# Projecting x instead of the normalised y: a second, features-first copy of x in a pre-norm attention and FFN block

### Which function is being tuned?

```python
x = x + attn(layernorm(x)); x = x + ffn(layernorm(x))
# attn(y)
Q, K, V = relu(y Wq^T + bq) * decay, relu(y Wk^T + bk) * decay, y Wv^T + bv
KV, Ksum = K^T V (per head), K.sum(tokens)
Z = 1 / (Q . Ksum + eps)
attn = ((Q KV) * Z) Wo^T + bo
# ffn(y), each weight w replaced by clip(round(w / s), -1, 1) * s, s = mean|w|
ffn = (silu(y Wu^T) * (y Wg^T)) Wd^T
```

### What was edited?

The host gives x a second time with features first (`xT`, 2 MB more to load). TensorE takes the column means of Wk and Wq with a product, and VectorE subtracts them from the weights. K and Q are then projected from raw xT, and the eviction multiplies by rstd and adds the bias. The decay factor of K moves to the ReLUs on ScalarE. The turns of y and the splits of yT are gone; splits of xT take their place (GpSimd for batches 1 to 3). y itself stays, because K^T y uses it. For batches 2 and 3 K and Q come from one product 512 columns wide for each token tile: tiles 0 and 1 are made around step 5 of the FFN two batches ahead, tiles 2 and 3 in the next batch's FFN, one after each of the first two `up_gate` steps. The prologue is reordered on all engines, and the order of the loads with it. The diff, cut to its core:

```diff
--- before.py
+++ after.py
...
+def tokens_last(x):
+
+    return x.reshape(BATCHES, P, T, DH, P).transpose(0, 4, 3, 2, 1).reshape(BATCHES, P, DH, SEQ)
+
+
...
+            sp.dma_start(wkq_raw[:, :, 0:D], wkq[:, :, 0:D]).then_inc(wk_in, 16)
+            sp.dma_start(wkq_raw[:, :, D:2 * D], wkq[:, :, D:2 * D]).then_inc(wq_in, 16)
             load_x(0, 0, x0_in[0])
             load_x(0, 1, x0_in[1])
-            sp.dma_start(wkq_raw[:], wkq[:]).then_inc(wkq_in, 16)
+            for d in range(DH):
+                sp.dma_start(xT_raw[:, 0, d], xT[0][:, d]).then_inc(xT0_in[d], 16)
+            sp.dma_start(bias_all[:, B_K:B_O], bias[B_K:B_O].partition_broadcast(P)).then_inc(bkq_in, 16)
             sp.dma_start(cst[:], const[:]).then_inc(cst_in, 16)
-            sp.dma_start(bias_all[:], bias.partition_broadcast(P)).then_inc(bias_in, 16)
+            sp.dma_start(bias_all[:, B_O:B_END], bias[B_O:B_END].partition_broadcast(P)).then_inc(bo_in, 16)
             sp.dma_start(wu_raw[:], w_up[:]).then_inc(ffn_in[0], 16)
+            sp.dma_start(wvo_raw[:], wvo[:]).then_inc(wvo_in, 16)
+            sp.dma_start(wg_raw[:], w_gate[:]).then_inc(ffn_in[1], 16)
+            load_batch_T(1)
             load_batch(1)
-            sp.dma_start(wg_raw[:], w_gate[:]).then_inc(ffn_in[1], 16)
-            sp.dma_start(wvo_raw[:], wvo[:]).then_inc(wvo_in, 16)
             sp.dma_start(wd_raw[:], w_down[:]).then_inc(ffn_in[2], 16)
             for b in range(2, BATCHES):
+                load_batch_T(b)
                 load_batch(b)
             for b in range(LAST):
...
+            def low_of_weight(n):
+
+                c = part(n)
+                pool.wait_ge(s_w_hi, n + 1)
+                nc.gpsimd.tensor_tensor(w_lo[:, :, c], wkq_raw[:, :, c], w_hi[:, :, c].bitcast(F32),
+                                        ALU.subtract).then_inc(s_w_lo, 1)
+
+            def low_of_xT(b):
+                pool.wait_ge(s_xT_hi, b * DH + DH)
...
                 nc.gpsimd.tensor_tensor(hid_lo[:, i], hid[:, i], hid_hi[:, i], ALU.subtract).then_inc(s_hid_lo, 1)
+            low_of_weight(0)
             pool.wait_ge(filled, 1)
             rstd_and_shift(0)
-
-            pool.wait_ge(cst_in, 16)
-            pool.wait_ge(bias_in, 16)
-            pool.wait_ge(s_y, 2)
-            for t in range(T):
-                last = nc.gpsimd.tensor_scalar(decayed_bk[:, t], bk_all, decay[:, t:t + 1], 0.0, ALU.mult, ALU.add)
-            last.then_inc(bk_decayed, 1)
+            low_of_weight(1)
+            pool.wait_ge(bo_in, 16)
+            x_and_bias(0)
+            low_of_k(0)
             low_of_y(0)
-            low_of_k(0)
+            round_weight(0, wu_raw)
+            round_weight(1, wg_raw)
+            low_of_xT(1)
             rstd_and_shift(1)
-            round_weight(0, wu_raw)
-            x_and_bias(0)
-            round_weight(1, wg_raw)
             rstd(var2, rstd2, s_var2, s_rstd2, 0)
-            low_of_y(1)
             def ffn_and_attention(b):
                 low_of_hidden(0, b)
-                if b == 0:
-                    low_of_k(1)
+                low_of_y(b + 1)
                 low_of_hidden(1, b)
-                if b:
-                    low_of_y(b + 1)
+                low_of_k(b + 1)
                 low_of_hidden(2, b)
-                if b:
-                    low_of_k(b + 1)
                 x_and_bias(b + 1)
                 low_of_hidden(3, b)
                 if b + 2 <= LAST:
+                    low_of_xT(b + 2)
+                low_of_hidden(4, b)
+                if b + 2 <= LAST:
                     rstd_and_shift(b + 2)
-                low_of_hidden(4, b)
                 low_of_hidden(5, b)
                 rstd(var2, rstd2, s_var2, s_rstd2, b + 1)
                 low_of_hidden(7, b)
...
-                    act.wait_ge(s_qps, b * 2)
-                for h in range(DH):
-                    act.wait_ge(s_yT, b * DH + h + 1)
-                    nc.scalar.copy(yT_hi[:, h], yT_ps[b][h][:]).then_inc(s_yT_hi, 1)
+            def high_of_weight(n):
+                c = part(n)
+                act.wait_ge(s_wc, n + 1)
+                nc.scalar.copy(w_hi[:, :, c], wkq_raw[:, :, c]).then_inc(s_w_hi, 1)
+
+            def high_of_xT(b):
+
...
+                    act.wait_ge(xT_in[b - 1], 16)
+                    if b <= 2:
+                        act.wait_ge(s_qps, b * 2)
...
             def high_of_k(b):
...
-                    nc.scalar.activation(k_hi[:, t], k[:, t], ACT.Relu).then_inc(s_k_hi, 1)
-                    nc.scalar.activation(k[:, t], k[:, t], ACT.Relu).then_inc(s_k_relu, 1)
+                    wait_k(act, b, j)
+                    for t in range(2 * j, 2 * j + 2):
+                        last = nc.scalar.activation(k_hi[:, t], k[:, t], ACT.Relu, scale=decay[:, t:t + 1])
+                    last.then_inc(s_k_hi, 1)
+                    for t in range(2 * j, 2 * j + 2):
+                        last = nc.scalar.activation(k[:, t], k[:, t], ACT.Relu, scale=decay[:, t:t + 1])
+                    last.then_inc(s_k_relu, 1)
             def copy_ksum(b):
...
             act.wait_ge(warm_zeroed, 1)
             nc.scalar.activation(silu_first[:], minus_half[:, 0:1], ACT.Silu)
-            act.wait_ge(wkq_in, 16)
-            high_of_weight(0, wk_raw, wkT_hi)
-            high_of_weight(1, wq_raw, wqT_hi)
-            high_of_yT(0)
+            high_of_weight(0)
+            high_of_xT(0)
+            high_of_weight(1)
+            act.wait_ge(cst_in, 16)
+            high_of_k(0)
             high_of_y(0)
+            copy_ksum(0)
             sum_abs(0, wu_raw)
-            high_of_k(0)
+            copy_kxT(0)
             sum_abs(1, wg_raw)
-            copy_ksum(0)
-            norm1(1)
-            copy_kxT(0)
             sign_weight(0, quT)
             high_of_qz(0)
             high_of_m(0)
-            high_of_yT(1)
+            high_of_xT(1)
+            sign_weight(1, qgT)
             sum_abs(2, wd_raw)
-            high_of_y(1)
-            sign_weight(1, qgT)
+            norm1(1)
             sign_weight(2, qdT)
             high_of_y2T(0)
             act.wait_ge(up_scaled, 1)
             for b in range(LAST):
                 silu_of_up(0, b)
+                high_of_y(b + 1)
                 silu_of_up(1, b)
                 high_of_hidden(0, b)
-                if b == 0:
-                    high_of_k(1)
-                else:
-                    high_of_yT(b + 1)
+                high_of_k(b + 1)
                 high_of_hidden(1, b)
                 silu_of_up(2, b)
-                if b:
-                    high_of_y(b + 1)
                 high_of_hidden(2, b)
-                if b:
-                    high_of_k(b + 1)
                 silu_of_up(3, b)
                 high_of_hidden(3, b)
                 copy_ksum(b + 1)
...
                 silu_of_up(5, b)
+                if b + 2 <= LAST:
+                    high_of_xT(b + 2)
                 high_of_hidden(5, b)
                 silu_of_up(6, b)
...
-                nc.vector.tensor_tensor(lo[:], raw, hi[:].bitcast(F32), ALU.subtract).then_inc(w_lo, 1)
-
-            def low_of_yT(b):
-                for h in range(DH):
-                    dve.wait_ge(s_yT_hi, b * DH + h + 1)
-                    nc.vector.tensor_tensor(yT_lo[:, h], yT_ps[b][h][:], yT_hi[:, h].bitcast(F32),
-                                            ALU.subtract).then_inc(s_yT_lo, 1)
+            def centre_weight(n):
+
+                c = part(n)
+                dve.wait_ge(s_wmean, n + 1)
+                nc.vector.tensor_tensor(wkq_raw[:, :, c], wkq_raw[:, :, c],
+                                        attn_ps[n][:, 0:D].unsqueeze(1).broadcast_to([P, DH, D]), ALU.subtract).then_inc(s_wc, 1)
...
+                                            ALU.subtract).then_inc(s_xT_lo, 1)
...
                         t = 2 * j + i
-                        last = nc.vector.scalar_tensor_tensor(k[:, t], k_ps[b][j][:, part(i)], decay[:, t:t + 1], decayed_bk[:, t],
+                        last = nc.vector.scalar_tensor_tensor(k[:, t], k_ps[b][j][:, part(i)], rstd1[:, t:t + 1], bk_all,
                                                               ALU.mult, ALU.add)
                     last.then_inc(s_k, 1)
             def bias_q(b):
...
                     dve.wait_ge(s_qps, b * 2 + j + 1)
-                    nc.vector.tensor_tensor(q[:, part(j, 2)], q_ps[b][j][:].rearrange("p (t d) -> p t d", d=D),
-                                            bq_all.unsqueeze(1).broadcast_to([P, 2, D]), ALU.add).then_inc(s_q, 1)
+                    for i in range(2):
+                        t = 2 * j + i
+                        last = nc.vector.scalar_tensor_tensor(q[:, t], q_ps[b][j][:, part(i)], rstd1[:, t:t + 1], bq_all,
+                                                              ALU.mult, ALU.add)
+                    last.then_inc(s_q, 1)
+
+            def bias_kq(t, b):
+
+                dve.wait_ge(s_kqps, (b - 2) * T + t + 1)
```

(202 more changed lines are left out.)

68 lines of the change are left out of this document (37 added, 31 removed).

### Where does the old version spend its time?

The page is one execution under the profiler, slowest core; times in us unless marked ns, Lnnn a source line. Parts: engine busy times, 40 slices in busy tenths (PEclk is TensorE's granted clock), DMA queues, the critical chain, the costliest instruction groups (busy, mean ns, idle before and its releaser), DMA issues.

```text
span 184.5 us, 2832 instructions
## 1 busy us (share of the span) xinstructions
PE 166.8 (90%) x1100; PEld 123.2 (67%) x1100; DVE 126.5 (69%) x248; ACT 92.5 (50%) x150; POOL 81.0 (44%) x70
## 2 busy tenths in 40 slices
PE   6979945974999989989999999899999999899992
PEld 2369934962577778565889777557987786555661
DVE  1568997586819976877759957867449678753363
ACT  3279753915465234449833252389532425356450
POOL 2278961043098605322799122505990133225410
PEclk9999995597899999999999999999999999999999
DMA  5999400000000000002000000002000000020003
GB/s 163 316 424 422 164 0 0 2 0 0 4 0 0 0 0 5 0 0 114 4 2 2 0 4 0 0 10 107 0 0 4 0 0 0 4 114 0 0 0 114
DMA packets 2460, 9.11 MB, mean 49 GB/s; under 512 B 272, under 2 KB 400, under 8 KB 2064
## 3 DMA queue, kind: packets, MB, share of 16 engines
q1 hardware_dynamic: 2448, 8.95, 12.9%
HBM read 6.85 MB, written 2.10 MB: 48 GB/s over the span
## 4 chain that ended last, share of the span: by engine, by line
PE 70%; DVE 20%; DMA 3%; ACT 2%; issue 1%; DVEq 1%; POOL 1%; SPq 0%
PE up L937 8%; PE gate L937 7%; PE up L943 7%; PE gate L943 7%; PE down L960 6%; PE down L961 6%; DVE y L574 5%; DMA wkq_raw<-in_wkq_dram 3%; DVE qz L621 2%; PE bank_a L817 2%; DVE q_ksum L612 2%; DVE hid L674 2%; PE bank_b L920 1%; PE bank_a L909 1%; DVE q_sum L615 1%
## 5 line engine op out<-in xcount | busy, mean ns | idle before, releaser
L360 POOL TENSOR_TENSOR hid_lo<-hid,hid_hi 128x512 f16<-128x512 f32 x27 | 31.7, 1174 | 62.0 <-ACT hid_hi L473 62.0
L674 DVE SCALAR_TENSOR_TENSOR hid<-silu,hid_scale,gate 128x512 f32<-128x512 f32 x31 | 23.1, 746 | 19.6 <-PE gate L943 13.2
L466 ACT ACTIVATE silu<-up,up_scale 128x512 f32<-128x512 f32 x32 | 22.0, 686 | 26.6 <-PE up L943 25.9
L960 PE MATMUL down<-qdT,hid_hi 128*128 128x256 f16 x128 | 29.3, 273 | 0.0
L961 PE MATMUL down<-qdT,hid_lo 128*128 128x256 f16 x128 | 29.2, 273 | 0.0
L473 ACT CAST hid_hi<-hid 128x512 f16<-128x512 f32 x31 | 19.2, 619 | 19.6 <-DVE hid L674 19.5
L326 POOL TENSOR_TENSOR rstd<-var,minus_half 128x4 f32<-128x4 f32 x8 | 12.1, 1518 | 26.1 <-DVE var L569 26.1
L937 PE MATMUL up<-y2T_hi,quT 128*128 128x512 f16 x64 | 19.6, 387 | 0.4 <-ACT y2T_hi L462 0.4
L937 PE MATMUL gate<-y2T_hi,qgT 128*128 128x512 f16 x64 | 19.4, 386 | 0.0
L943 PE MATMUL up<-y2T_lo,quT 128*128 128x512 f16 x64 | 19.0, 379 | 0.0
L943 PE MATMUL gate<-y2T_lo,qgT 128*128 128x512 f16 x64 | 19.0, 379 | 0.0
(11 more groups left out here) (191 smaller groups left out, 377.8 us busy)
## 6 DMA issues: line engine op xcount, KB each, us to landing
x_all<-in_x_dram SPq DMA_DIRECT2D x3, 512.0 KB, 15.4
out_dram<-x_all SPq DMA_DIRECT2D x3, 512.0 KB, 2.6
wu_raw<-in_w_up_dram SPq DMA_DIRECT2D x1, 1024.0 KB, 9.4
wg_raw<-in_w_gate_dram SPq DMA_DIRECT2D x1, 1024.0 KB, 12.1
wd_raw<-in_w_down_dram SPq DMA_DIRECT2D x1, 1024.0 KB, 14.7
x_all<-in_x_dram SPq DMA_DIRECT2D x2, 256.0 KB, 3.1
wkq_raw<-in_wkq_dram SPq DMA_DIRECT2D x1, 512.0 KB, 5.6
wvo_raw<-in_wvo_dram SPq DMA_DIRECT2D x1, 512.0 KB, 12.6
```

Of the source, the lines that this page charges most:

```text
L360: nc.gpsimd.tensor_tensor(hid_lo[:, i], hid[:, i], hid_hi[:, i], ALU.subtract).then_inc(s_hid_lo, 1)
L466: nc.scalar.activation(silu[:, e % 2], up_ps[e % 2][:], ACT.Silu, scale=up_scale[:]).then_inc(s_silu, 1)
L674: nc.vector.scalar_tensor_tensor(hid[:, e % HID_BUFS], silu[:, e % 2], hid_scale[:], gate_ps[e % 2][:], ALU.mult, ALU.mult).then_inc(s_hid, 1)
L960: mm(ps, hid_hi[:, e % HID_BUFS, tok], qdT[:, e], start=e == 0 and t % 2 == 0, stop=False, skip_group_check=True)
```

### How long did it take before?

| what | value |
|---|---|
| time, median of 3 runs | 188.3 us (186.6 to 190.08) |
| profiled execution, its own time | 186.74 us |
| its span in the profile | 184.5 us |
| mean granted TensorE clock | 0.961 |
| PE busy | 166.8 us (90%) |
| DVE, ACT, POOL busy | 126.5, 92.5, 81.0 us |
| PE busy in 17 to 40 us, granted clock | 18.50 of 23.00 us, 0.78 |
| PE busy in 68 to 105 us, granted clock | 36.20 of 37.00 us, 1.00 |
| PE busy in 105 to 140 us, granted clock | 34.21 of 35.00 us, 1.00 |
| DMA busy share, 0 to 17 us | 0.90 at 325 GB/s |
| HBM read, written | 6.85, 2.10 MB |

### What was expected?

Engines waiting on one another bound the kernel up to the first FFN product, then TensorE's work from 68 to 140 us. About 2 us from the steady part and 1 us from the prologue took 188.3 to 185.2 us, range 180.5 to 190.

### Did it help?

New time over old: 1.0661, so slower.

| | before | changed |
|---|---|---|
| median | 187.45 us (186.24 to 190.08, 4 runs) | 199.28 us (197.89 to 200.43, 4 runs) |
| ratio, 95% interval | | 1.0661 [1.0558, 1.0763] |
| span of the profiled execution | 184.5 us | 196.8 us |
| first FFN product of batch 0 | 45.78 us | 46.03 us |
| from there to the first FFN product of batch 1 | 36.61 us, TensorE idle 1.33 | 45.45 us, idle 4.08 |

The page of the changed kernel: busy time, then the 40 slices.

A forecast was written before the change was run, and what follows sets the result against it.

The forecast's parts named there:

- steady part: Batches' FFN stretch, 68 to 140 us, TensorE about 98% busy: turns saved and waits filled, less new stalls, net gain about 2 us.
- Turns of y: Steady part, batches 2 and 3: eight transposes of about 1.9 us each batch disappear from TensorE, about 3.8 us gained.
- The stall at down(1): FFN steps: y_lo between the first two hid_lo, down(1) right after down(0); 1 to 1.5 us in three batches, about 3.5 us lost.
- Filling ahead of the turn of y2: Before the y2 turns: 512-wide products fill more of TensorE's 6.4 us of waits for y or y2, gaining about 1.5 us.
- The prologue: Before the first FFN product: K starts near 9 us, q_ksum about 17; most is given back, FFN about 1 us earlier.
- strongest case on the other side: Each down(1) stall is 3 us, the late w_down sign delays the FFN 3 us: 192 us; over 2% slower had chance 0.14.

### Why was the prediction wrong?

The forecast was 185.2 us (180.5 to 190), with a chance of 0.14 for a time over 2% slower; the kernel takes 199.28. The main cause is that the change took work off TensorE, or moved it, without shortening the chains on ScalarE, VectorE and GpSimd that this work used to cover. Between the first FFN product and batch 3 TensorE idles 12.55 us against 2.92. The prediction's step that failed is its steady part, a net gain of about 2 us: it set one kind of new stall against the turns saved, and put the new order of the FFN steps and the joining of K and Q at no cost. Undone one after the other, these gave back 3.0 and 4.9 us. The layout itself costs nothing and brings nothing: with xT, the centred weights and rstd at eviction kept, but the old order of the FFN steps on every engine and K and Q projected one after the other, the kernel took 187.05 us (1.0021 [0.9992, 1.005] of before).

Four steps lead there from 1.0661. Each is a difference of two measured ratios, the percentages taken of 187.4 us; their intervals are about 0.3 to 1 per cent wide on each side, so the smaller ones are rough. They also hold for this sequence of undoing only.

| undone, one after the other | ratio to before | share |
|---|---|---|
| nothing (the change) | 1.0661 | |
| the sign of w_down ahead of y2T_hi in the prologue | 1.0442 | 4.1 us |
| the new order of the FFN steps on all engines | 1.0283 | 3.0 us |
| joined products of K and Q, three of four token tiles ahead of up_gate(2), now all behind it | 1.0153 | 2.4 us |
| the joining of K and Q | 1.0021 | 2.5 us |

The first two shares are mixed. Moving the sign alone shows 1.8 us between the profiled executions, not 4.1. The second step shortens the time from the first FFN product to batch 3 by 5.2 us (126.1 to 121.0), and gives 1.8 us back in the prologue (first FFN product at 46.16 us, not 44.41), as y_lo of batch 1 is again made there beside norm2.

Point by point:

- **Turns of y: mis-sized.** The prediction took 3.8 us for the turns of batches 2 and 3, from two transposes in 0.48 us at 43.67 us. The granted clock was 0.78 over that row and 0.50 behind it. At full clock the eight transposes of batch 2 ran from 85.88 to 86.76 us, 0.88 us. The gain was 1.8 us.
- **The stall at down(1), the second `down` step, now right behind down(0): right mechanism, half the size.** The prediction had 3.5 us for three batches. It came to 6.1 us, and in batch 0 half clock followed from 60.3 to 63.9 us, 1.8 us more. The prediction saw y_lo on GpSimd, ahead of the low part of the hidden values, hid_lo(1), that down(1) reads. The binding link was ScalarE: K's last ReLUs (98.72 to 100.42 us in batch 1) stand ahead of the high part, hid_hi(1). Moving hid_hi(1) and hid_lo(1) ahead, nothing else, made the kernel slower (203.64 us), as the waits went on to k_lo and qz.
- **Filling ahead of the turn of y2: the step that failed in sign.** The prediction expected 1.5 us of gain out of 6.4 us of waits for a y. Only 2.4 us of them lay in the steady part, 0.79 us ahead of each turn of y2; 3.46 us were in the prologue. The products did fill the wait for y2, but norm2 (which writes y2) ahead of hidden(7) made hid_lo(7) late, and down(7) waited 4.2 us in three batches. With norm2 put back the time stayed at 199.85 us, and y2 was waited for 4.4 us.
- **The prologue: 1 us of gain forecast, none came.** K did start earlier, but at 10.38 us and not near 9: it waited for xT, which landed at 9.6 us. q_ksum came at 19.95 us and not at 17, since norm1 of batch 0 took 3.99 us on VectorE where it had taken 1.38. At the end norm2 of batch 0 was faster, 1.38 us against 3.25 with y_lo beside it before, but the sign of w_down ahead of y2T_hi took that back: the FFN starts 0.25 us later. Then 4.0 us of FFN products ran at half clock against 1.6 before, which was not priced. With the sign moved behind y2T_hi alone the kernel took 195.82 us; half clock lasted 3.4 us even so.
- **Moved products: missed.** The prediction counted tiles 0 and 1 of K and Q, which the change makes at the end of the batch before, only as filling. Moving them back alone gave 201.06 us, so their place is not the loss; the chain behind the last K tile is.
- **The joined product: missed.** It saves TensorE hardly anything (24 products at 0.23 us against 48 at 0.12 us, 0.2 us a batch), and the prediction set no cost against it. With K first and Q second, the 2.9 us of Q cover K's eviction, ReLUs and split. Joined, the last K comes with the last Q. With the joined products behind up_gate(2) and the old order elsewhere, GpSimd waited 1.53 us for the last K and the kernel took 189.68 us.

The prediction's strongest case on the other side was 192 us, with stalls of 3 us each and an FFN that starts 3 us later. Its terms add up to about 195 us: 9 us of stalls and 3 us of delay against 5.3 us of gain. Both mechanisms are real, but it had neither the half clock nor the waits at down(7) and qz.

What stays open: the order of the FFN steps was undone on all engines at once. Single moves in it (hid_hi and hid_lo first, y_lo early, norm2 late, the two tiles back) gave 199.8 us or more, so this share belongs to the orders together and wasn't split further. How much of the 4.1 us is the sign's is open too: with the same prologue, the first FFN product came between 45.81 and 47.66 us in five profiled executions.

### What carries over to other kernels?

Where one engine is at 98% and its products cover chains on three others, taking products away shows the chain. For each product removed or moved, ask which chain runs beneath it, and count what is left between the chain's last input and its reader: here, behind the last K and Q product, 2.6 us of products over 4.3 us of steps on VectorE, ScalarE and GpSimd. Joining two products saved nothing where the second was the cover for the evictions of the first. Price a product only from a row at the clock that the stretch in question has, and allow for the half clock that may follow a wait.

### What did the runs show of the hardware?

Half clock is a large, uneven part of a wait's price. Pairs of 512-wide float16 products took 0.85 us at a granted clock of 0.50 and 0.43 us at 1.00, so 512 columns took 0.425 and 0.215 us; the two levels are 1.2 and 2.4 GHz. The Trainium skill, "TensorE: Matmul & The Clock Gate", section "Wait — 56ns, not 53.3ns?", has back-to-back products start every N ÷ 1.2 GHz while cold and N ÷ 2.4 GHz plus about 2.5 ns once warm; for 512 columns that is 426.7 and 215.7 ns. The trace agrees, with 425 and 215 ns.

Waits of the same length were not followed by the same clock. In the changed kernel the 2.66 us wait in batch 0 was followed by 0.50, and its waits of 1.71 and 1.72 us in batches 1 and 2 by 1.00. With the new layout, the joined products and the old order of the FFN steps, a wait of 2.16 us for k_lo in batch 1 was followed by 0.52 and one of 2.15 us in batch 2 by 1.00. The same kernel with four ReLUs of k in place of eight waited 2.38 us in each of the two batches, and 1.00 followed both times.

VectorE slows down beside GpSimd. In the changed kernel the four normalising operations of a batch took 1.38 us with GpSimd idle and 3.99 us beside k_lo. q_ksum took 2.95 us beside y_lo and 1.21 us at 109.16 us, where GpSimd fell idle; its other two, beside GpSimd for a part, took 1.95 and 2.37 us. The timelines of VectorE and GpSimd of the changed kernel:

```profile
14.29 3.99 DVE L619 TENSOR_SCALAR y<-x_all,mv,rstd 128x256 f32<-128x256 f32 x4
...
19.95 2.95 DVE L669 SCALAR_TENSOR_TENSOR q_ksum<-kq,ksum 128x1024 f32<-128x1024 f32 x1
...
40.80 1.38 DVE L619 TENSOR_SCALAR y<-x_all,mv,rstd 128x256 f32<-128x256 f32 x4 [0.83 <-POOL rstd L360]
```

```profile
15.05 2.75 POOL L387 TENSOR_TENSOR k_lo<-kq,k_hi 128x512 fp32r<-128x512 f32 x2
...
19.44 2.38 POOL L370 TENSOR_TENSOR y_lo<-y,y_hi 128x1024 fp32r<-128x1024 f32 x1 [1.63 <-ACT y_hi L459]
```

Moving GpSimd's work shows it from the other side. In the kernels with the old order of the FFN steps GpSimd makes y_lo of batch 1 just when VectorE normalises for y2 of batch 0. Those four operations (the 1.38 us that end the first list above) took 3.32 us in all four of these kernels, and 1.38 us in the six in which y_lo comes elsewhere. One of the four:

```profile
40.98 2.34 POOL L370 TENSOR_TENSOR y_lo<-y,y_hi 128x1024 fp32r<-128x1024 f32 x1
41.12 3.32 DVE L629 TENSOR_SCALAR y<-x_all,mv,rstd 128x256 f32<-128x256 f32 x4 [0.83 <-POOL rstd L360]
```

The Trainium skill, "GPSIMD Engine Reference", section "1. Specifications", says that GpSimd's SBUF interfaces are shared with VectorE, with contention for VectorE instructions that have two SBUF inputs or run in a two-port mode. The trace agrees for q_ksum, which reads kq and ksum from SBUF (2.95 against 1.21 us). The normalisation reads one tensor, x_all, and slows down as well (3.32 against 1.38 us); whether it runs in a two-port mode no run here shows.
